# Experts write their weighted rows to the output themselves, in place of a final gather and add

**Trace summary.** How to read it: one execution, slowest core, us unless ns; L and a number is a source line. 1 busy time by engine, 2 the same in 40 slices (tenths; PEclk the granted TensorE clock), 3 DMA queues, 4 the chain that set the end, 5 groups by cost and what they waited for, 6 DMA issues and landing times. The chain is left out here.

```text
span 2335.5 us, 32273 instructions
## 1 busy us (share of the span) xinstructions
PE 1903.4 (81%) x9854; PEld 967.5 (41%) x9854; DVE 1502.9 (64%) x4039; ACT 924.6 (40%) x1172; POOL 499.3 (21%) x387
## 2 busy tenths in 40 slices
PE   4989997666534772899988999699999999999990
PEld 4535554334322440233332333233333326777770
DVE  7468875998995984878775777478777742011002
ACT  4023433323211331166654666366666673212220
POOL 4000001667664555200000000000000041000005
PEclk7999999877765995599998999799999999999995
DMA  4200000000002449201313050403131002112305
GB/s 136 91 1 0 0 0 1 1 1 1 0 0 89 126 133 182 63 1 17 50 18 49 1 65 2 65 2 43 24 43 23 1 1 114 59 67 108 116 12 155
DMA packets 60382, 108.48 MB, mean 46 GB/s; under 512 B 12240, under 2 KB 43216, under 8 KB 57424
## 3 DMA queue, kind: packets, MB, share of 16 engines
q1 hardware_dynamic: 51664, 92.93, 17.0%
q0 software_dynamic: 8576, 13.78, 2.1%
HBM read 70.62 MB, written 35.91 MB: 46 GB/s over the span
## 5 line engine op out<-in xcount | busy, mean ns | idle before, releaser
L1784 DVE TENSOR_REDUCE at_peak<-at_pM 128x1 f32<-128x512 f32 (+3 forms) x1120 | 712.7, 673 | 248.7 <-PE at_pM L1631 143.4
L1734 ACT ACTIVATE at_prob<-at_pS 128x1024 f32<-128x1024 f32 (+3 forms) x640 | 549.9, 897 | 352.7 <-PE at_pS L1657 180.7
L1631 PE MATMUL at_pM<-op_k,op_q 96*128 96x512 bf16 (+3 forms) x1280 | 433.2, 369 | 60.5 <-ACT at_masksb L1723 32.1
L1657 PE MATMUL at_pS<-op_q,op_k 97*128 97x512 bf16 (+3 forms) x1280 | 359.8, 351 | 35.6 <-issue 33.9
L1631 PEld LDWEIGHTS at_pM<-op_k,op_q 96*128 96x128 bf16 x1280 | 118.3, 98 | 445.9 <-DVE at_peak L1784 373.6
L1671 PE MATMUL at_pO<-at_prob,op_v 128*17 128x512 f32 (+3 forms) x2560 | 299.4, 540 | 0.0
L1596 POOL DMA_DIRECT2D op_q<-at_mrow x128 | 61.3, 486 | 900.9 <-ACT at_mrow L1742 895.4
L883 POOL TENSOR_TENSOR pk_prod<-pk_a,pk_ex 128x2048 f32<-128x2048 f32 x32 | 117.9, 3685 | 429.5 <-DVE pk_a L975 429.5
L1657 PEld LDWEIGHTS at_pS<-op_q,op_k 97*128 97x128 bf16 x1280 | 116.2, 99 | 139.7 <-issue 41.1
L1987 PE MATMUL me_pH<-me_xT,ex_w 128*128 128x320 f32 x512 | 140.9, 436 | 0.6 <-DVE me_xT L2035 0.6
L1997 PE MATMUL me_pO<-ex_w,me_h 128*128 128x256 f32 x640 | 139.6, 379 | 0.6 <-ACT me_h L2018 0.6
(11 more groups left out here) (233 smaller groups left out, 2575.9 us busy)
## 6 DMA issues: line engine op xcount, KB each, us to landing
ex_w<-in_w SPq DMA_DIRECT2D x16, 1024.0 KB, 10.0
split_rows<-pj_parts SPq DMA_DIRECT2D x32, 384.0 KB, 3.3
op_q<-split_rows SPq DMA_DIRECT2D x48, 256.0 KB, 9.2
op_k<-split_rows SPq DMA_DIRECT2D x48, 256.0 KB, 19.4
moe_in<-ss_zeros SPq DMA_DIRECT2D x20, 256.0 KB, 3.1
ex_xe<-moe_in SPq DMA_DIRECT2D x8, 640.0 KB, 4.5
moe_out<-me_eo POOLq DMA_DIRECT2D x8, 640.0 KB, 10.3
v_padded<-pj_vp SPq DMA_DIRECT2D x32, 136.0 KB, 2.9
```

Of the source, the lines that this page charges most:

```text
L1631: last = nc.tensor.matmul(bank, q[0:MROW, s, h, i * P:(i + 1) * P], k[0:MROW, s, h, ch * BLK:ch * BLK + width], start=True, stop=ch < qt)
L1657: last = nc.tensor.matmul(pS[:, pair, x, r * P:], k[0:ROWS, s, h, kt * P:(kt + 1) * P], q[0:ROWS, s, h, qt * BLK + r * P:(qt + 1) * BLK], ...
L1734: nc.scalar.activation(prob[:, step % RING, pair * 2:pair * 2 + 2, r * P:], pS[:, pair, :, r * P:], ACT.Exp, scale=HD ** -0.5).then_inc(p_ ...
L1784: nc.vector.tensor_reduce(peak[:, heads[0]:heads[0] + n, qs, ch], pM[:, bank_of(it, u), 0:n * width].rearrange("p (h k) -> p h k", h=n), A ...
```

**Old kernel.**

| | before |
|---|---|
| time, median of 3 runs | 2342.05 us (2337.32 to 2343.07) |
| profiled execution, span | 2335.5 us |
| PE busy | 1903.4 us (81%) |
| DVE busy | 1502.9 us (64%) |
| ACT busy | 924.6 us (40%) |
| POOL busy | 499.3 us (21%) |
| 1983.5 to 2281.0 us, the experts | PE busy 291.6 of 297.5 us |
| 2281.0 to 2335.5 us, the last block | PE busy 0, DVE 13.4, POOL 32.2 of 54.5 us |

**Task.**

```python
probs = softmax(x @ gate_w.T + gate_b)
idx, top_prob = argmax(probs), max(probs)
pos = (place of the token among those of its expert)
keep = pos < capacity                       # capacity = 640
buf = zeros((E, capacity, D)).at[idx, pos].add(x * keep)
hdn = relu(einsum('ecd,edf->ecf', buf, w1) + b1)
eout = einsum('ecf,efd->ecd', hdn, w2) + b2
out = eout[idx, pos] * (top_prob * keep)    # a dropped token gets 0
...
x = x + attention(xn) + out
```

**Change tried.** Each scattered row carries two more values, its token number and its gate weight, so that rows in DRAM have 258 values. Slots that no token fills carry the number 4,096. The sum after attention is stored twice, as `summed` and as the first state of the output. For each expert GpSimd gathers the summed rows of its tokens by those numbers, VectorE multiplies the expert's rows by the weights and adds the summed rows, and GpSimd scatters the result to the output; numbers out of bounds are skipped. The second block is gone.

```diff
+ROW = D + 2
...
-        moe_in = nc.dram_tensor("moe_in", (SLOTS + TOK, D), F32, kind="Internal").ap()
-        moe_out = nc.dram_tensor("moe_out", (SLOTS, D), F32, kind="Internal").ap()
-
-        weight = keep("weight", [P, TILES])
-        gather_at = keep("gather_at", [P, TILES], I32)
+        moe_in = nc.dram_tensor("moe_in", (SLOTS + TOK, ROW), F32, kind="Internal").ap()
+        summed = nc.dram_tensor("summed_rows", (TOK, D), F32, kind="Internal").ap()
...
-        zeros = sb("zeros", [P, 2 * D])
+        empty = sb("empty", [P, 2, ROW])
...
+                pool.wait_ge(zero_ok, 1)
+                nc.gpsimd.memset(empty[:, :, D:D + 1], float(TOK)).then_inc(zero_ok, 1)
...
-                then(nc.vector.tensor_tensor(weight[:], v[:, MX, :], v[:, KEEP, :], ALU.mult))
+                nc.vector.tensor_scalar(rows[:, :, D], trash[:], -float(SLOTS), None, ALU.add)
+                nc.vector.tensor_tensor(rows[:, :, D + 1], v[:, MX, :], v[:, KEEP, :], ALU.mult)
...
-        self.xe = [sb(f"xe_{s}", [P, CT, D]) for s in range(2)]
+        self.xe = [sb(f"xe_{s}", [P, CT, ROW]) for s in range(2)]
...
+        summed_ok, out_ok = sem("ao_summed_ok"), sem("ao_out_ok")
+        views = [(t, t_ok) for t, t_ok in ((summed.rearrange("(t p) d -> p t d", p=P), summed_ok),
+                                           (out.rearrange("b (t p) d -> p (b t) d", p=P), out_ok))]
         with nc.Block() as block:
             @block.sync
             def _(sp):
                 experts.load_biases(sp)
                 for s in range(2):
                     experts.load(sp, s, s)
+                for j in range(BLOCKS):
+                    sp.wait_ge(left, (j + 1) * SUB + 2)
+                    tiles = slice(j * SUB, (j + 1) * SUB)
+                    for t, t_ok in views:
+                        sp.dma_start(t[:, tiles, :], res[:, tiles, :]).then_inc(t_ok, 16)
...
-        AHEAD = 4
-        y = [sb(f"y_{n}", [P, SUB, D]) for n in range(AHEAD)]
+        at = [sb(f"at_{s}", [P, CT], I32) for s in range(2)]
+        base = [sb(f"base_{s}", [P, CT, D]) for s in range(2)]
...
+                        sp.wait_ge(y_ok, (pair * 2 + s - 1) * CT)
                         experts.load(sp, pair * 2 + s, s)
...
-                dve.nop().then_inc(stored, 2)
                 dve.nop().then_inc(x_left, 2)
                 dve.nop().then_inc(o_left, 2)
                 dve.wait_ge(b_ok, 32)
+                for s in range(2):
+                    nc.vector.memset(base[s][:], 0.0).then_inc(based, 1)
...
-                        dve.wait_ge(stored, e + 1)
+                        dve.wait_ge(base_in[s], (pair + 1) * 16 * CT)
+                        if not isinstance(pair, int) or pair > 0:
+                            dve.wait_ge(sent[s], pair * 16 * CT)
                         for t in range(CT):
                             dve.wait_ge(o_made, e * CT + t + 2)
                             nc.vector.tensor_tensor(eo[s][:, t, :], pO[:, t % 2, 0:D],
                                                     b2[:, bass.ds(e, 1), :].rearrange("p a d -> p (a d)"), ALU.add).then_inc(o_left, 1)
+                            dve.wait_ge(o_left, e * CT + t + 3)
+                            nc.vector.scalar_tensor_tensor(eo[s][:, t, :], eo[s][:, t, :], xe[s][:, t, D + 1:], base[s][:, t, :],
+                                                           ALU.mult, ALU.add).then_inc(y_ok, 1)
...
-                with pool.Fori(0, EXPERTS // 2) as pair:
+                def bases(pair, s):
+
+                    pool.wait_ge(e_in[s], pair * 48 + 48)
+                    if pair > 0:
+                        pool.wait_ge(sent[s], pair * 16 * CT)
+                    nc.gpsimd.tensor_copy(at[s][:], xe[s][:, :, D]).then_inc(at_ok, 1)
+                    pool.wait_ge(at_ok, pair * 2 + s + 1)
+                    for t in range(CT):
+                        pool.indirect_dma_start(base[s][:, t, :], None, summed,
+                                                bass.IndirectOffsetOnAxis(ap=at[s][:, t:t + 1], axis=0),
+                                                bounds_check=TOK - 1, oob_is_err=False).then_inc(base_in[s], 16)
+
+                def two_experts(pair, final):
                     for s in range(2):
-                        e = pair * 2 + s
-                        pool.wait_ge(o_left, (e + 1) * CT + 2)
-                        pool.dma_start(moe_out[bass.ds(e * CAP, CAP), :].rearrange("(t p) d -> p t d", p=P), eo[s][:]).then_inc(e_out[s], 16)
-                        pool.wait_ge(e_out[s], (pair + 1) * 16)
-                        pool.nop().then_inc(stored, 1)
-
-        got = [sem(f"me_got{j}") for j in range(BLOCKS)]
-        done, stored = sem("me_done"), sem("me_stored")
-        rows_out = out.rearrange("b (t p) d -> p (b t) d", p=P)
-        with nc.Block() as block:
-            @block.gpsimd
-            def _(pool):
-                for j in range(BLOCKS):
-                    if j >= AHEAD:
-                        pool.wait_ge(done, (j - AHEAD + 1) * SUB)
-                    for t in range(SUB):
-                        at = j * SUB + t
-                        pool.indirect_dma_start(y[j % AHEAD][:, t, :], None, moe_out,
-                                                bass.IndirectOffsetOnAxis(ap=gather_at[:, at:at + 1], axis=0)).then_inc(got[j], 16)
-
-            @block.vector
-            def _(dve):
-                for j in range(BLOCKS):
-                    dve.wait_ge(got[j], 16 * SUB)
-                    for t in range(SUB):
-                        at = j * SUB + t
-                        nc.vector.scalar_tensor_tensor(res[:, at, :], y[j % AHEAD][:, t, :], weight[:, at:at + 1], res[:, at, :],
-                                                       ALU.mult, ALU.add).then_inc(done, 1)
-
-            @block.sync
-            def _(sp):
-                for j in range(BLOCKS):
-                    sp.wait_ge(done, (j + 1) * SUB)
-                    sp.dma_start(rows_out[:, j * SUB:(j + 1) * SUB, :], res[:, j * SUB:(j + 1) * SUB, :]).then_inc(stored, 16)
-                sp.wait_ge(stored, 16 * BLOCKS)
+                        if not (final and s):
+                            bases(pair + s, 1 - s)
+                        for t in range(CT):
+                            pool.wait_ge(y_ok, (pair * 2 + s) * CT + t + 1)
+                            pool.indirect_dma_start(flat, bass.IndirectOffsetOnAxis(ap=at[s][:, t:t + 1], axis=0),
+                                                    eo[s][:, t, :], None, bounds_check=TOK - 1, oob_is_err=False).then_inc(sent[s], 16)
+
+                pool.wait_ge(based, 2)
+                pool.wait_ge(summed_ok, 16 * BLOCKS)
+                bases(0, 0)
+                pool.wait_ge(out_ok, 16 * BLOCKS)
+                for pair in range(EXPERTS // 2):
+                    two_experts(pair, pair == EXPERTS // 2 - 1)
+                for s in range(2):
+                    pool.wait_ge(sent[s], EXPERTS // 2 * 16 * CT)
```

More of the change, by code:

```diff
@@ L92, in program @@
         early.close()
-        rows = ctx.enter_context(nc.sbuf_tensor("rows", [P, TILES, D], F32))
+        rows = ctx.enter_context(nc.sbuf_tensor("rows", [P, TILES, ROW], F32))
         scatter_at = ctx.enter_context(nc.sbuf_tensor("scatter_at", [P, TILES], I32))
@@ L100, in program @@
             operands = Operands(nc, sem, ahead, rowsT, v_pad)
-            route(nc, sem, logits, weight, gather_at, scatter_at, places, operands, identb)
+            route(nc, sem, logits, rows, scatter_at, places, operands, identb)
         with ExitStack() as c3:
@@ L105, in program @@
             ahead.close()
-            ctxt = rows[:].rearrange("p t d -> p (t d)").rearrange("p (g t c) -> p g t c", g=BATCH * HG, c=HPG * HD)
+            ctxt = rows[:].rearrange("p t d -> p (t d)")[:, 0:TILES * D].rearrange("p (g t c) -> p g t c", g=BATCH * HG, c=HPG * HD)
             experts = Experts(nc, sem, inp, ahead, moe_in)
-            attention_out(nc, sem, res, ctxt, wo, ident, experts)
-        moe(nc, sem, res, weight, gather_at, moe_out, ident, out, experts)
+            stores = attention_out(nc, sem, res, ctxt, wo, ident, experts, summed, out)
+        moe(nc, sem, summed, stores, ident, out, experts)
 class Steps:
@@ L460, in _ @@
             def _(sp):
-                sp.wait_ge(zero_ok, 1)
+                sp.wait_ge(zero_ok, 2)
                 n = SLOTS // (2 * P)
@@ L465, in _ @@
                     sp.dma_start(moe_in[k * 2 * P:(k + 1) * 2 * P, :].rearrange("(p a) d -> p (a d)", p=P),
-                                 zeros[:]).then_inc(zeroed, 16)
+                                 empty[:].rearrange("p a d -> p (a d)")).then_inc(zeroed, 16)
                 sp.wait_ge(zeroed, 16 * n)
@@ L471, in _ @@
                 nc.gpsimd.memset(vw[:], 0.0).then_inc(vw_zero, 1)
-                nc.gpsimd.memset(zeros[:], 0.0).then_inc(zero_ok, 1)
+                nc.gpsimd.memset(empty[:], 0.0).then_inc(zero_ok, 1)
+                pool.wait_ge(zero_ok, 1)
```

(30 more changed lines are left out.)

**Estimate beforehand.** TensorE was taken to bound the expert stage, with a tail behind it in which TensorE idles. The terms summed as 2342.05 - 46.7 (tail) + 3.4 (head) = 2298.8 us, predicted as 2299 us, range 2288 to 2314 us.

**After the run.** Faster: a run takes 1.5% less time than it did.

| | before | changed |
|---|---|---|
| median of 4 runs, the same chip | 2339.99 us (2337.32 to 2343.07) | 2303.14 us (2301.89 to 2305.75) |
| ratio, 95% interval | | 0.9845 (0.9831 to 0.9859) |
| profiled execution, span | 2335.5 us | 2303.8 us |

The ratio makes the kernel 36.3 us faster (33.0 to 39.5 us). A second comparison of the same two kernels gave 0.9834 (0.9815 to 0.9854), 38.9 us. The traced execution of the kernel before was the fastest of its four (2337.32 us) and that of the changed kernel the slowest (2305.75 us), so the two spans lie closer together, 31.7 us, than the medians.

The account below looks back on a forecast made before the run.

Parts of the forecast that it names:

- the serial tail behind the last expert: After the last expert row, TensorE idle: 32 gathers in a row, adds and stores take 54.7 us; the change saves 46.7 us.
- The new tail is about 8 us: Behind the last bias add: multiply-add 0.48 us, one scatter landing in 6.0 us, 1.5 us for waits and the end.
- Five gathers and five scatters per expert are hidden behind TensorE: Expert stage: GpSimd's transfers take about 13 us per expert, within the 37 us that an expert takes.
- VectorE has room for the multiply-adds: Expert stage: VectorE has 3.0 us idle between output tiles for 0.5 us more work each.
- The two clears cost 2.4 us and the last two stores 1 us at the head: Head of the expert stage: clears before the first transposes' copies and attention's last row stores are exposed, 3.4 us in the sum.
- Nothing changes ahead of the experts: Before the expert stage: left unstated; the sum has no term for it beside the tail's 46.7 us and the head's 3.4 us.
- The strongest way to the other side: Expert stage: ten bounds-checked transfers at 5 us each last 50 us against 37, GpSimd bounds it, about 2400 us; slower 0.04.

**Why the prediction came out right, and where its terms were off.**

The forecast was 2299 us, 43 us less than the 2342.05 us of before, in a range of 2288 to 2314 us. Measured were 2303.14 us in one comparison and 2300.67 us in another, by the ratios 36.3 and 38.9 us under the kernel before. **The main cause is the one that was forecast: the serial tail behind the last expert is gone.** From the last bias add to the end of the span the kernel took 54.7 us and now takes 10.5 us, while the eight experts last 294.3 us in both. Of the old tail, 22.5 us were the price of 32 gathers that GpSimd issued one after another: with direct loads of the same bytes in their place the tail was 32.1 us. The rest was the store of the rows, the barrier and 8.4 MB of loads and stores with TensorE idle.

- *The new tail is about 8 us.* It is 10.5 us. The sum took 0.5 us for a multiply-add, 6.0 us for the landing of the last scatter, from the old scatters, which shared the DMA engines with other loads, and 1.5 us for waits and the end. The last scatter lands in 2.1 us, 3.9 us less than the term; waits and the end take 7.9 us, 6.4 us more than the term, and 7.1 of them pass behind the landing with nothing that the trace shows. The two errors were of opposite sign and left 2.5 us; that the term came out so near was luck. The Trainium skill's page "DMA: Bandwidth & Descriptors", section "Anatomy of one DMA — SWDGE (gpsimd) path", puts such a transfer at 2.0 us and bytes over 436 GB/s, an estimate of 2.3 us for 128 KB; the trace comes out a little above it, with medians of 2.7 us for the gathers and 2.5 us for the scatters in this stage. The last scatter, at 2.1 us, moved almost nothing (0 GB/s from 2294.5 to 2298.0 us).
- *Five gathers and five scatters per expert are hidden behind TensorE.* Right. With the 40 gathers left out the stage, from the first transpose to the last bias add, lasted 300.3 us, with them 300.0 us.
- *VectorE has room for the multiply-adds.* Right: 485 ns each, and the stage is no longer.
- *The two clears cost 2.4 us and the last two stores 1 us at the head.* Right in size: from attention's last add to the first hidden product the kernel took 3.7 us and now takes 7.3 us, 3.6 us more in place of 3.4 us. The clears take 1.12 us each, with 0.21 us between them; stores and clears together hold the first copy up by 3.2 us, and 0.4 us more come with the transposes, which took up to 477 ns at a granted clock of 0.50 (1.2 GHz) after 2.5 us in which TensorE was idle.
- *Nothing changes ahead of the experts.* This is the step that missed; it was not even put as a term. In one trace of the changed kernel attention's last add ended 8.8 us later than before, in another 2.9 us later. One thing that varies there is when the output bias of attention lands, for which TensorE waits: 17.3 to 23.7 us after its issue in six traces where the scatter of the routed rows runs beside it, and 13.3 us in both where the scatter is held back. It makes most of the 8.8 us, where attention's first product came 5.0 us later behind the start of routing's sums, and little of the 2.9 us, where it came 0.9 us later. The rest lies on both sides of that wait: routing's sums started 1.8 and 3.1 us later, and attention, from first product to last add, took 2.0 us more and 1.1 us less; over eight traces it took 1058.5 to 1063.9 us, and two traces of the same code up to its end ended it 2.8 us apart. Rows of 258 values alone, without the rest of the change, made no difference that can be told from none (+1.9 us, -1.4 to +5.4 us). So the 2.9 to 8.8 us are partly spread, of this meeting of transfers and of the stages around it, and perhaps partly the change itself, whose three traces with the scatter running had the bias latest (19.6 to 23.7 us, against 17.3 to 18.5 us in the three others); how much of each is open. On the timed runs, tail and head give 44.1 - 3.6 = 40.5 us, and the measured 36.3 and 38.9 us leave 4.2 and 1.6 us for what lies ahead of the experts.
- *The strongest way to the other side was that bounds-checked transfers hold GpSimd for 5 us each.* It did not happen: they take 1.0 us each, those with skipped slots too, as the unchecked gather did (0.98 us).

**What to carry to other kernels.**

A pass that stands behind the last stage with TensorE idle is worth most of its length if its work can be hung on to each step of that stage and the engines that do it have room: here 44.1 of 54.7 us, less 3.6 us of preparation at the head. What remains is one step's share and the end of the program. Price that end by the same kind of transfer with the queues idle, and leave a few us for what follows its landing. And where an engine waits for a small load at the start of a stage, look at what else is on the DMA engines: here one wait that let a bulk scatter begin after the small loads gave 6.3 us in the kernel before and, the medians set side by side, 7.4 or 9.8 us in the changed one, by which of its two comparisons is taken.

**What the runs showed of the hardware.**

- A scatter on GpSimd's queue slows a load on SyncE's queue that shares the DMA engines: the bias of attention landed in 13.3 us without and in 17.3 to 23.7 us with it. The Trainium skill's page "DMA: Bandwidth & Descriptors", section "Queues, rings and completion order", says that each DMA engine takes turns between the queues it has work for, a packet at a time; the slower landing fits that, though no trace here shows the turns themselves.
- Behind the landing of the last GpSimd transfer the span went on for 7.1 us with 80 indirect transfers in the expert stage, in each of three traces, and for 3.8 us with 40, in one. In the kernel before the last output store was SyncE's, and the span ended 0.4 us behind it (issued at 2332.2 us and landed 2.9 us later, against 2335.5 us). Whether it is the number of GpSimd's transfers that sets this was not tried by itself.
- Slots out of bounds cost GpSimd nothing extra (0.98 to 1.04 us for each scatter, 0.97 us in the median for an unchecked one), and the last two scatters, issued from 2291.1 us on while the DMA engines moved 0 GB/s, landed in 2.1 us against a median of 2.5 us.
- In the kernel before TensorE's granted clock stood at 1.2 GHz (0.50) from attention's first product, at 921.0 us, to 986 us; from 988 us on it was 1.00. In the changed kernel, with the first product 6.8 us later, the rise to 2.4 GHz came some 12 us later, and the delay was 9.2 us at the loads for attention's second round, 1111.1 against 1101.9 us. With the scatter held back in the kernel before, the first product came 3.4 us earlier and the rise still about 1 us later, so the one does not simply follow the other.
